# Order of group weights in the drain, of the MLP sums on ScalarE, and of the late weight loads in one metaformer layer

### What does this kernel compute?

```python
qkv = ln(x) @ W_qkv                                   # 12 heads of 32
attn = softmax(q @ k.T * scale, axis=-1)              # 1024 x 1024 per head
gw = softmax(q @ gp.T / softplus(t), axis=-1)         # 20 groups
attn = attn * (gw @ gw.T)
attn = attn / (attn.sum(axis=2, keepdims=True) + 1e-8)
x = x + (attn @ v) @ W_proj
h = gelu(ln(x) @ kron(fc_1, fc_2).T)                  # 384 -> 1536
out = x + h @ kron(proj_1, proj_2).T
```

### What does the change do?

Four things move. (1) In the drain, for tiles 86, 88, 90, 92 and 94, the group weights of the next, odd tile are issued ahead of the pair of attention-value tiles, not in the step behind it. (2) The partial projection of the second token tile (`project_early(1)`) goes behind the last attention values, in place of two filler matmuls. (3) In the MLP, ScalarE's copies of the sums come one gelu later, and the transposes of chunks 2 and 3 are issued one to three hidden pairs earlier. (4) The loads of the third group's q, k, v weights and of four weight tensors of the tail, issued at the end of the start-up stacking, are issued in step 14.

```diff
--- before.py
+++ after.py
@@ -135,12 +135,17 @@
-TAKE_Z, TAKE_MLP = (4, 9, 15), (8, 14, 20)
+TAKE_Z, TAKE_MLP = (4, 9, 15), (9, 15, 21)
 FOLDED = TT - CHUNK
 PROJECT_AT, BACK_AT = (3, 5, 8), (11, 17, 23)
-TURN_AT = {5: (2, 3), 10: (4,), 11: (5,), 16: (6,), 17: (7,)}
+TURN_AT = {5: (2, 3), 9: (4, 5), 14: (6, 7)}
 OUT_AT = {9: (0, 1, 2), 15: (3, 4, 5), 21: (6, 7, 8)}
 STEPS = TILES + LAG + AV_LAG + 2
+
+
+def early_weights(j):
+
+    return DRAIN + 3 <= j < TILES - 1 and j % AV_RUN == 0
 def s_bank(s):
@@ -459,13 +464,15 @@
             stack_first_q(1, stacked[0])
             for hd in (1, 2):
                 stack_both(hd)
-            sp.dma_start(wqkv[:, 2, :, :, :], w_qkv[:, 2, :, :, :]).then_inc(qkv_in, 16)
-            for dst, src in ((w_last[:, 0:DIM], w_proj_last), (p1_s[:, :, :], p1),
-                             (p2_s[:, :], p2_blocks), (p2_row[:, :], p2)):
-                sp.dma_start(dst, src).then_inc(weights_in, 16)
-
-
-            jobs = []
+
+            def load_weights(_):
+
+                sp.dma_start(wqkv[:, 2, :, :, :], w_qkv[:, 2, :, :, :]).then_inc(qkv_in, 16)
+                for dst, src in ((w_last[:, 0:DIM], w_proj_last), (p1_s[:, :, :], p1),
+                                 (p2_s[:, :], p2_blocks), (p2_row[:, :], p2)):
+                    sp.dma_start(dst, src).then_inc(weights_in, 16)
+
+            jobs = [(LAG + 1, load_weights, 0)]
             for hd in range(HEADS):
                 g = hd // HG
                 if g > 0:
@@ -1069,8 +1076,8 @@
             def weigh_values(j):
                 hd, m = divmod(j, TT)
-                if j >= TILES - BY_HAND:
-                    project_early(j - TILES + BY_HAND)
+                if j == TILES - BY_HAND:
+                    project_early(0)
                 if j == 0:
                     pe.wait_ge(alt_free, FILL_TURNS // 2)
@@ -1087,7 +1094,7 @@
             for s in range(STEPS):
                 j = s - LAG
-                if 0 <= j < TILES:
+                if 0 <= j < TILES and not early_weights(j - 1):
                     group_weights(j)
                 if False:
                     for tile in s_at(s):
@@ -1101,6 +1108,8 @@
                     pe.wait_ge(q0_whole, NC)
                     logits(0, 1, LOGIT_BANKS[1]).then_inc(logit0_mm, 1)
+                if early_weights(j):
+                    group_weights(j + 1)
                 if j % AV_RUN == 0 and AV_RUN <= j <= TILES:
                     for tile in range(j - AV_RUN, j):
                         weigh_values(tile)
@@ -1188,8 +1197,8 @@
                 for _ in range(n):
                     pe.matmul(ps[:, H_BANKS[1], :], fc1_s[:, 0:P], fc1_s[:, 0:CH], start=True, stop=True)
+            project_early(1)
             pe.wait_ge(fc1_ok, 3)
-            stay_awake(2)
             project_last(0)
             project_last(1)
             stay_awake(1)
```

### What did one profiled run look like?

The page is one execution under the profiler, slowest core; times in us unless marked ns, Lnnn a source line. Parts: engine busy times, 40 slices in busy tenths (PEclk is TensorE's granted clock), DMA queues, the critical chain, the costliest instruction groups (busy, mean ns, idle before and its releaser), DMA issues.

```text
span 318.6 us, 6251 instructions; the slowest of 8 cores (315.2 to 318.6 us)
## 1 busy us (share of the span) xinstructions
PE 304.6 (96%) x2035; PEld 210.2 (66%) x2035; DVE 270.5 (85%) x516; ACT 251.4 (79%) x397; POOL 176.0 (55%) x395
## 2 busy tenths in 40 slices
PE   7999869999999999999999999999999999999895
PEld 6888757666756667676766676766666665544572
DVE  3749966998999999999989999999999996666953
ACT  1245878979989999888897899999999896652692
POOL 4557744647974486357675666844634445552400
PEclk9999997999999999999999999999999999999999
DMA  6685896033027314620600734246040040000014
GB/s 173 172 247 131 191 223 148 5 83 80 8 67 189 79 33 117 159 59 1 148 19 1 184 84 102 47 113 164 10 97 22 5 107 11 11 5 14 1 51 148
DMA packets 14434, 27.99 MB, mean 88 GB/s; under 512 B 4418, under 2 KB 9186, under 8 KB 14402
## 3 DMA queue, kind: packets, MB, share of 16 engines
q1 hardware_dynamic: 13346, 26.16, 33.4%
q10 hardware_dynamic: 1056, 1.43, 1.7%
HBM read 5.44 MB, written 1.57 MB: 22 GB/s over the span
## 4 chain that ended last, share of the span: by engine, by line
PE 77%; DVE 9%; issue 5%; DMA 3%; ACT 3%; SPq 2%; POOL 1%; DVEq 0%
PE ps L1054 15%; PE ps L1084 14%; PE ps L1035 12%; PE ps L1016 12%; PE ps L960 5%; DVE neg_s L1330 4%; PE ps L968 3%; PE ps L995 3%; PE ps L903 3%; DVE attn L1344 3%; PE ps L1152 2%; PE ps L1164 2%; DMA y<-x 2%; SPq L385 1%; PE ps L1122 1%
## 5 line engine op out<-in xcount | busy, mean ns | idle before, releaser
L1344 DVE CUSTOM_DVE_ANT_0 attn<-ps,attn 128x1024 f32<-128x1024 f32 x96 | 117.1, 1219 | 19.2 <-PE ps L1054 16.9
L816 ACT ACTIVATE attn<-ps 128x1024 f32<-128x1024 f32 x96 | 98.4, 1025 | 28.7 <-PE ps L1035 27.3
L1330 DVE TENSOR_SCALAR_CACHE_REDUCE neg_s<-ps 128x1024 f32<-128x1024 f32 x96 | 116.1, 1214 | 3.7 <-PE ps L1016 3.7
L837 ACT ACTIVATE neg_s<-neg_s,neg_max 128x1024 f32<-128x1024 f32 x96 | 110.0, 1146 | 2.0 <-DVE neg_s L1330 2.0
L640 POOL TENSOR_TENSOR crec<-csum,minus_one 128x1 f32<-128x1 f32 x95 | 52.0, 548 | 81.4 <-DVE csum L1344 79.5
L1054 PE MATMUL ps<-gb_st,ga_st 96*128 96x512 f32 x192 | 71.0, 451 | 1.3 <-DVE csum L1344 1.2
L1035 PE MATMUL ps<-q_st,k_st 98*128 98x512 f32 x192 | 60.9, 398 | 3.8 <-DMA q_st<-lse_lo 2.6
L1016 PE MATMUL ps<-k_st,q_st 96*128 96x512 f32 x192 | 63.8, 416 | 0.5 <-DMA k_st<-k_lo 0.3
L1084 PE MATMUL ps<-attn,vc 128*32 128x256 f32 x768 | 51.6, 385 | 0.0
L1035 PEld LDWEIGHTS ps<-q_st,k_st 98*128 98x128 f32 x192 | 35.9, 189 | 13.7 <-issue 3.0
L1016 PEld LDWEIGHTS ps<-k_st,q_st 96*128 96x128 f32 x192 | 33.6, 190 | 15.3 <-DVE neg_s L1330 7.5
(11 more groups left out here) (134 smaller groups left out, 327.6 us busy)
## 6 DMA issues: line engine op xcount, KB each, us to landing
ga_st<-g_hi SPq DMA_DIRECT2D x24, 128.0 KB, 2.3
gb_st<-g_hi SPq DMA_DIRECT2D x24, 128.0 KB, 2.3
k_st<-k_hi SPq DMA_DIRECT2D x23, 128.0 KB, 2.3
q_st<-q_hi SPq DMA_DIRECT2D x22, 128.0 KB, 2.3
k_st<-k_lo SPq DMA_DIRECT2D x12, 128.0 KB, 2.4
ga_st<-g_lo SPq DMA_DIRECT2D x12, 128.0 KB, 2.4
gb_st<-g_lo SPq DMA_DIRECT2D x12, 128.0 KB, 2.3
attn_t<-o_s SPq DMA_DIRECT2D x47, 32.0 KB, 1.9
```

The lines of the kernel that those rows point to most:

```text
L816: act.activation(attn[:, j % RING, :], wide(st_bank(j)), ACT.Exp).then_inc(st_exp, 1)
L837: act.activation(neg_s[:, s % COPIES, :], neg_s[:, s % COPIES, :], ACT.Exp, bias=neg_max[:, s:s + 1], scale=-1.0, accum_out=row_sum[:, s:s ...
L1330: dve.tensor_scalar(neg_s[:, s % COPIES, :], wide(s_bank(s)), -1.0, 3.4e38, ALU.mult, ALU.min, accum_out=neg_max[:, s:s + 1]).then_inc(s_m ...
L1344: dve.tensor_tensor_reduce(a, wide(gg_bank(j)), a, 1.0, 1e-8, ALU.mult, ALU.add, csum[:, j:j + 1]).then_inc(a_ok, 1)
```

### What were the times without the change?

| | before |
|---|---|
| time, median of 3 runs | 322.08 us (321.88 to 323.13) |
| profiled execution, its own time | 320.38 us |
| span of its slowest core (core 3) | 318.6 us, clock 0.995 |
| spans of the other seven cores | 315.2 to 316.6 us, clock 1.000 |
| busy: PE, DVE, ACT, POOL | 304.6, 270.5, 251.4, 176.0 us |

### What was expected?

TensorE was taken to bound nearly the whole span (304.6 of 318.6 us), leaving only its gaps: loads 2.2, drain 1.8 and MLP 0.4 us, together 4.4 us off, giving 317.7 us, range 315.9 to 319.9.

### Faster or slower?

Run time went down by 1.3%.

| | before | after |
|---|---|---|
| time, median | 322.6 us (4 runs) | 317.91 us (4 runs) |
| ratio of the first measurement | | 0.987, 95% interval 0.982 to 0.992 |
| the same two kernels measured again, later | 320.66 us (16 runs) | 317.83 us (12 runs) |
| ratio of the second measurement | | 0.9915, interval 0.988 to 0.995 |
| there: a core's span, median of all cores and runs | 316.3 us | 313.8 us |

Ratios and spans leave disturbed runs out; the medians in the first and third rows keep them. The change is faster, by 2.5 us on a typical core, and by about 2.7 us in the better sampled comparison. The 4.1 us of the first ratio stand on three to four runs a side.

The account below looks back on a forecast made before the run.

Parts of the forecast that it names:

- Loads: Before the first transposed scores: moving 1.2 MB of weights to step 14 quickens an issue and the log sums' landing; counted 2.2 us.
- 1.3 to 1.8 us on every core: Log sums without the weights ahead: 0.8 us off the SyncE issue, 0.5 to 1 off the landing.
- The 1.5 us for a core whose clock fell: Around the log-sum wait: 1.5 us more gained on a core whose TensorE clock fell.
- Drain: Tail of attention: group weights ahead let VectorE's multiplication run under the attention values; terms sum to 1.8 us.
- pairs with projection work gained nothing: Drain: pairs with projection work already fill TensorE and were forecast to gain nothing.
- A pair without projection work: Drain: the two pairs without projection work, at 3.72 us a pair, were to gain 0.45 us each.
- The end of the drain: Last pair's multiplication starts 0.6 us earlier, final values no longer behind `project_early(1)`: about 0.9 us.
- MLP: MLP: a gelu fills ScalarE's waits of 1.29 and 0.58 us for the sums before the copy; 0.4 us in all.
- The period hardly shrinks: MLP: TensorE is almost full, so the 4.27 us per chunk hardly shrinks.
- The way to the other side: Log sums wait for issues, drain gain given back, late loads delay next heads some 3 us: 323.5 us; no separate chance.

### Why was the prediction right, and where its sizes were off?

The forecast was 317.7 us, 4.4 us off in all, and 317.91 us was measured: right in time and direction. As a sum of causes it was too large. On the same pair of kernels with more runs the ratio is 0.9915, or 2.7 us, and a typical core's span fell by 2.5 us. That the time was met to 0.2 us is luck: the 322.08 us that the 4.4 were taken from were the median of three runs, and 16 later runs of the same kernel had 320.66. A high start and a sum 1.7 us too large cancelled.

**The main cause.** Three shortened stretches of TensorE's chain add up: the wait for the log sums, which the weight loads no longer delay; the drain, where VectorE's multiplication now runs under the attention values and the fillers are gone; and the MLP, where ScalarE no longer waits for the sums of the first three chunks. Per core, medians of the profiled runs before and after: 1.17 us before the first transposed scores, less 0.29 us given back; 1.23 us in the drain; 0.60 us in the MLP: 2.7 us. With the loads moved alone the kernel took 318.79 us against 320.36 (ratio 0.995); with the drain changed alone 320.06 (0.999); with the MLP alone 319.57 (0.996); with all but the loads' move 320.19 (0.998). So on a typical core the drain is the largest term.

On the chip of these four kernels the loads' move was the largest in the measured time: drain and MLP together took 1.7 us off a typical core and 0.1 us off the slowest one while the loads stayed early. Why so little is not shown. In the profiled run the drain and the MLP were as short on the slowest core as on the others, so it lost its time ahead of them. That core had its log sums latest (6.56 us, and a fall of the clock behind them), but with the drain changed alone the slowest core had them in time (3.42 us) and lost its clock earlier. The intervals of these ratios are wide too: 0.994 to 1.001 for the last, whose lower end is the typical core's whole gain. So this split of the time is much less certain than that of the stretches.

**Loads (2.2 us forecast, 0.9 us on a typical core, 1.6 us in the kernel with this part alone).** The step held in kind: the 1.2 MB of weights delayed an issue (1.47 us before, 0.57 after, on core 7) and the landing of what was sent behind them (stacks 4.3 us before, 2.3 after). What failed is the size "1.3 to 1.8 us on every core". With the log sums in time VectorE's row maximum is the limit: from the first log-sum transpose to the first transposed scores it takes 3.23 to 3.31 us on all 24 profiled cores of the kernels with the loads in step 14, and cores that had waited little won little (3.26 to 6.56 us on 40 cores with the loads early).

The forecast did not count the give-back either: GpSimd splits the next heads' q behind the landing of head 3's stack and makes the second tile of attention values 0.3 us late. The middle, from the first transposed scores to the twelfth log-sum transpose, grew by it from 217.18 to 217.47 us. Cores with the loads early show the same 217.5 us where their log sums happened to be in time and the clock stayed up, so it comes from the earlier log sums and not from the loads in step 14.

The 1.5 us for a core whose clock fell was well sized where it occurs (the middle took 218.73 us on that core before, 217.18 on the median core), and falls toward the 1.2 GHz level (0.50) behind the log sums did go: they stand on 6 of the 40 cores with the loads early and on none of the 24 with them in step 14. But the place was not the only one: at 34 to 40 us a clock falls on 3 of the 40 and on 4 of the 24. On core 1 after the change the view by windows shows it:

```profile
32.00:34.00 2.00, 0.73 (x2) 0.30 (x2) 1.97 (x5) 2.00 (x4) 1.92 (x2) 1.00 0.89 209
34.00:36.00 2.00, 1.87 (x10) 1.77 (x11) 2.00 (x5) 1.94 (x4) 1.84 (x5) 0.69 0.75 172
36.00:38.00 2.00, 2.00 (x10) 1.80 (x9) 1.00 (x3) 1.67 (x4) 0.62 (x1) 0.50 0.44 102
```

The first time is TensorE's busy time, the third number from the right its granted clock: 0.73 of 2.00 us busy, and then 0.50, the 1.2 GHz level. The Trainium skill (TensorE: Matmul & The Clock Gate, What's actually happening) states that the gate answers to how busy the array has been; the order of these rows agrees. They do not show why one core falls and another does not: core 0 of the kernel before was busy for 0.72 us of the two from 44 to 46 us and kept its full clock.

**Drain (1.8 us forecast, 1.23 measured).** The mechanism held: VectorE's multiplication left the chain of the pairs, and pairs with projection work gained nothing (3.77 us before and after, core 7). The sizes did not. A pair without projection work saves 0.22 us (3.72 to 3.50, core 7), not 0.45, because two pairs of matmuls ahead of the values still come behind short waits for VectorE and ScalarE (0.64 and 0.74 us where 0.46 us is possible). A term was left out: the first pair starts 0.47 us later, since one more tile's group weights stand ahead of it. The end of the drain, "about 0.9 us", gave more: from the fifth pair of values to the last head's projection it takes 3.80 us instead of 5.06. Together 0.45 and 1.26 less 0.47 are the 1.23 us, within rounding. With the order changed alone the drain gained 0.43 us; moving the second early projection behind the last values and dropping the fillers gave the other 0.80 us.

**MLP (0.4 us forecast, 0.60 measured).** "The period hardly shrinks" missed: it grew from 4.27 to 4.42 us in the first chunk and fell to 3.58 in the second.

**The way to the other side** (the log sums wait for the issues and not for the weights, the drain's gain is given back behind it, and the late loads delay later heads, for 323.5 us) did not occur. (Its 323.5 us is not the sum of these terms either: 322.08 less the 0.4 of the MLP and with 3 added is 324.7.) Sent in step 14, the loads delayed no later stack: the stacks issued next behind them land after 2.3 us on core 7 as before, and the middle is 217.5 us both after and in the kernel with the drain changed alone, where the loads stay early. And nothing of the drain's gain was given back: the stretch behind it, from the last head's projection to the first MLP sums, takes 12.02 us in all kernels.

### What carries over to other kernels?

A bulk load that is needed late should be sent after the small transfers that the critical engine waits for, even where the issuing queue has idle time at the early place: here 1.2 MB sent 4 us ahead cost stacks 2 us of landing and a typical core 0.7 to 1.0 us. Where the time is that of the slowest of 8 cores, first measure stretches between markers on every core: here the drain and the MLP were good to 0.04 us where the ratio is good to 0.3%, and a gain of 1.7 us on a typical core did not show in the time of ten runs. When an engine leaves the chain, count what the next one allows, not the whole of the wait.

### What did the runs show of the hardware that was not expected?

The kernels with the loads moved alone, the drain alone, the MLP alone, and all but the loads' move ran on one chip. There many cores showed a granted clock that is neither at the 1.2 nor at the 2.4 GHz level for long stretches; core 6 with the loads moved alone, by windows (the third number from the right is the granted clock):

```profile
24.00:34.00 10.00, 9.66 (x54) 8.21 (x53) 9.76 (x22) 6.29 (x12) 7.95 (x9) 0.81 0.57 131
```

It held 0.81 in each window of 2 us in this stretch, and twelve 128x128 matmuls took 1.78 to 1.82 us there against 1.50 to 1.54 us on core 1 of the kernel after, at full clock. It stands in all four of these kernels, and neither before nor after the change in the first measurement, nor in the two kernels profiled later on another chip. It lengthens the stretch from the first scores to the first log-sum transpose (17.38 us with the loads alone, against 16.96) and leaves the drain and the MLP as they are.

But where it comes is not free of the kernel. In the three of these kernels that keep the loads early it came a second time, between 41 and 59 us, on 14 of 24 profiled cores; with the loads moved alone it did so on none of eight. The clocks of all runs agree: a core's mean clock was below 0.990 in 64 of 248 records of the kernel before on that chip, in 69 of 232 of the three, and in none of 80 with the loads moved alone. So part of the 1.6 us that the loads' move alone took off the time there may be this clock. How much was not measured.
